# Sums of two weight matrices taken by ScalarE between its exponentials, in place of VectorE

## The chip, the cores and the metric

The kernel runs on one core of a Trainium2 chip. The metric is the time of the device for one execution, in microseconds, as a median of several runs. Lower is better. PE is the matrix engine (TensorE), DVE is VectorE, ACT is ScalarE, POOL is GpSimd, SP is the engine that issues most transfers.

## What is computed

A cross attention followed by a feed-forward layer with quantized weights, for 2048 tokens of width 256, with a context of 1601 rows. The attention has 4 heads of width 64; keys are the context and the tokens. The part that the change touches is the size of the feed-forward weights:

```python
def weight_quant(w):
    scale = 1.0 / jnp.clip(jnp.mean(jnp.abs(w)), 1e-05)
    return jnp.clip(jnp.round(w * scale), -1, 1) / scale
...
h = bit_linear(x, w1)          # w1: 1024 x 256
h = depthwise_conv1d(h.transpose(0, 2, 1), conv_w, conv_b)
h = jax.nn.silu(h.transpose(0, 2, 1))
return bit_linear(h, w2)       # w2: 256 x 1024
```

The mean of |w| over each matrix is needed before its weights can be rounded.

## The kernel before

Each engine has its own instruction stream, written out by hand, and the streams meet in semaphores. For the lengths of this case each engine runs a straight program (no loops), with `nq` = 5.

After the projections the attention runs in 8 units (4 chunks of 512 tokens, 2 pairs of heads). A unit has `nq` = 5 quads, and a quad has four tiles `j` of 128 keys. For each tile PE makes the scores of two heads (`score`, 6 matmuls, line 1684) in one of two PSUM buffers `sc`, ACT takes the exponential of 128x1024 numbers into `prob` (`exponential`, line 1296), DVE takes the part that 16 bits leave out (`remainder`, line 721), and PE multiplies both with the values (`values`, lines 1701 to 1703) into `heads`. Within a quad PE runs: scores 2 and 3, values 0 and 1, scores 0 and 1 of the next quad, values 2 and 3. So half a quad is a pair of score products and then the value products of the pair before. Score `j` overwrites the buffer of tile `j - 2`, so it waits for that exponential (`exp_done`); values `j` wait for the remainder (`rest_ready`).

At the end of a unit DVE inverts the row sums and weighs the heads (`sums_inverted`, `heads_weighed`) before PE may start the values of the next unit.

The weights `w1` and `w2` are loaded by SP (lines 423 and 424) into `w1raw` (a part of `xs`) and `w2raw` (a part of `cbuf`), 2048 numbers per partition each. In the first unit DVE sums the sizes of each half of them (`weights_summed`, line 728, four times 128x1024 numbers into a column of `wsum`) between remainders of the third, fourth and fifth quad. PE adds the columns over the partitions (`weights_total`, line 1556, behind the last values of the first unit), DVE makes the mean and its inverse (`weights_mean`) in the first quad of the second unit, and ACT then rounds the weights in four pieces between its exponentials (`weights_rounded`, line 1285).

`arena` is a large scratch tile; the words that the change uses lie in the later `xd`, ahead of its first use there.

Of the kernel before, what the change touches and what calls it, by code (L numbers as in the profile page):

```python
# [7 lines left out]
ALU = mybir.AluOpType  # L8
ACT = mybir.ActivationFunctionType
AX = mybir.AxisListType  # L10
# [6 lines left out]
P = 128  # L17
# [49 lines left out]
def xattn_ffn(  # L67
# [3 lines left out]
    S, D = x.shape[1], x.shape[2]  # L71
# [4 lines left out]
    HID = w1.shape[0]  # L76
# [28 lines left out]
    with es:  # L105
        def sb(name, shape, dt):
            return es.enter_context(nc.sbuf_tensor(name, shape, dt))

        def sem(name):
            return es.enter_context(nc.semaphore(name))  # L110
# [38 lines left out]
        wsum = sb("wsum", [P, 4], F32)  # L149
# [16 lines left out]
        arena = sb("arena", [P, 11268], F32)  # L166
        at = [0]

        def view(words):
            at[0] += words  # L170
            assert at[0] <= arena.shape[1]
            return arena[:, at[0] - words:at[0]]
# [16 lines left out]
        xd0 = at[0]  # L189

        xd = view(KD * 2 * (S + 2) // 2).bitcast(F16).rearrange("p (k e c) -> p k e c", k=KD, e=2)
        y = view(2 * D).rearrange("p (t d) -> p t d", t=2)
        dq16 = view(2 * D).bitcast(F16).rearrange("p (e t d) -> p e t d", e=2, t=2)
        ost = cbuf[:, 0:2 * D].rearrange("p (t d) -> p t d", t=2)
# [14 lines left out]
        w1raw = xs[:, T + J:T + 2 * J, :].rearrange("p j d -> p (j d)")  # L209
        w2raw = cbuf[:, 0:KD * HID]  # L210
# [23 lines left out]
        s = {n: sem(n) for n in names}  # L234
# [70 lines left out]
        def wait(engine, name, value):  # L305

            if not isinstance(value, int) or value > 0:
                engine.wait_ge(s[name] if isinstance(name, str) else name, value)
# [260 lines left out]
        def _(dve):  # L569
            e = nc.vector  # L570
# [138 lines left out]
            def over(low, high, body):  # L709

                if isinstance(high, int):
                    for i in range(low, high):
                        body(i)
                else:
                    with dve.Fori(low, high) as i:
                        body(i)

            def remainder(n, j):

                dve.wait_ge(exp_done[j], n + 1)  # L720
                e.scalar_tensor_tensor(out=rest[:, j, :, :], in0=prob[:, j, :, :], scalar=SHRINK, in1=probh[:, j, :, :],  # L721
                                       op0=ALU.mult, op1=ALU.subtract).then_inc(rest_ready[j], 1)

            def weights_summed(n):

                dve.wait_ge(s["w_ffn"], 32)
                half = (w1raw, w2raw)[n // 2][:, n % 2 * (HID * D // P // 2):(n % 2 + 1) * (HID * D // P // 2)]
                e.tensor_reduce(wsum[:, n:n + 1], half, AX.X, ALU.add, apply_absolute_value=True).then_inc(s["wabs_ready"], 1)

            def weights_clipped(w):  # L730

                src = (w1raw, w2raw)[w]
                dve.wait_ge(s["wround_ready"], 2 * w + 2)
                e.tensor_scalar(src, src, ROUND_HALF - 1.0, ROUND_HALF + 1.0, ALU.max, ALU.min).then_inc(s["wq_ready"], 1)

            def weights_mean():
                dve.wait_ge(s["wsum_ps"], 1)
                step = Chain(dve, s["wmean_step"], 0)
                step(e.tensor_reduce(wmean[:, 2:4], bx[:, 0:4].rearrange("p (w n) -> p w n", w=2), AX.X, ALU.add))
                step(e.tensor_scalar(wmean[:, 0:2], wmean[:, 2:4], 1.0 / (HID * D), QUANT_EPS, ALU.mult, ALU.max))  # L740
                e.reciprocal(wmean[:, 2:4], wmean[:, 0:2]).then_inc(s["wmean_ready"], 2)

                dve.wait_ge(s["w_rest"], 64)
                e.tensor_scalar(cw[:, :, :], cw[:, :, :], wmean[:, 0:1], None, ALU.mult)

            def remainders(n):
                for j in range(QUAD):
                    remainder(n, j)
# [3 lines left out]
            def sums_inverted(v):  # L752
                dve.wait_ge(s["out_ready"], v + 1)
                e.reciprocal(rec[:, :, :], wide[:, :, :, DH]).then_inc(s["rec_step"], 1)

            def heads_weighed(v, c, hp):
                dst = att[:, bass.ds(c * SUB, SUB), hp * 2 * DH:(hp + 1) * 2 * DH].rearrange("p s (e d) -> p e s d", e=2)
                dve.wait_ge(s["rec_step"], v + 1)
                settle(v)
                for eh in range(2):  # L760
                    last = e.tensor_tensor(dst[:, eh, :, :], wide[:, eh, :, 0:DH],  # L761
                                           rec[:, eh, :].rearrange("p (s a) -> p s a", a=1).to_broadcast([P, SUB, DH]), ALU.mult)
                last.then_inc(s["heads_done"], 1)
# [117 lines left out]

            def first_two_units(nq):

                over(1, nq - 3, remainders)
                for q in range(3):
                    remainder(nq - 3 + q, 0)
                    weights_summed(q)
                    remainder(nq - 3 + q, 1)
                    remainder(nq - 3 + q, 2)
                    if q == 2:  # L890
                        weights_summed(3)
                    remainder(nq - 3 + q, 3)
                remainder(nq, 0)
                sums_inverted(0)
                heads_weighed(0, 0, 0)
                remainder(nq, 1)
                weights_mean()
                remainder(nq, 2)
                remainder(nq, 3)
                remainders(nq + 1)  # L900
                for w in range(2):
                    remainder(nq + 2 + w, 0)
                    remainder(nq + 2 + w, 1)
                    weights_clipped(w)
                    remainder(nq + 2 + w, 2)
                    remainder(nq + 2 + w, 3)
                over(4, nq, lambda i: remainders(nq + i))
                e.memset(xd[:, :, :, 0:1], 0.0)
                e.memset(xd[:, :, :, S + 1:S + 2], 0.0).then_inc(s["pad_done"], 1)
# [197 lines left out]
            with dve.Else():  # L1107
                nq = quads
# [5 lines left out]
                with dve.Else():  # L1114
# [7 lines left out]
                    for hp in range(HP):  # L1122
                        with dve.Fori(0, T) as t:
# [3 lines left out]
                            for eh in range(2):  # L1127
                                m = (t + hp * T) * 2 + eh
                                e.memset(largest_score[:, 0:1], -3e38).then_inc(s["max_step"], 1)
                                with dve.Fori(0, nq) as i:  # L1130
                                    n = nq * m + i
# [52 lines left out]
        def _(act):  # L1184
            a_ = nc.scalar
# [80 lines left out]
            def over(low, high, body):  # L1266

                if isinstance(high, int):
                    for i in range(low, high):
                        body(i)  # L1270
                else:
                    with act.Fori(low, high) as i:
                        body(i)

            def last_high(nq):
# [2 lines left out]
                settle(nq)  # L1278
                a_.activation(kk[:, :, bass.ds(nq * 4 - 4, 2), 0, :], pk_late[0].rearrange("p t g c -> p g t c"), ACT.Copy).then_inc(s["kh_ready"], 1)

            def weights_rounded(w, half):

                src = (w1raw, w2raw)[w][:, half * (HID * D // P // 2):(half + 1) * (HID * D // P // 2)]
                act.wait_ge(s["wmean_ready"], 2)
                a_.activation(src, src, ACT.Identity, scale=wmean[:, 2 + w:3 + w], bias=shifts[:, 0:1]).then_inc(s["wround_ready"], 1)
# [7 lines left out]
            def exponential(n, i, j):  # L1293
                act.wait_ge(scores_ready[j], n + 1)
                settle(n)
                a_.activation(prob[:, j, :, :], sc[(j + 1) % 2][:, :, :], ACT.Exp, bias=kb[:, bass.ds(i * QUAD + j, 1)]).then_inc(exp_done[j], 1)  # L1296

            def exponentials(n, i):
                for j in range(QUAD):
                    exponential(n, i, j)  # L1300
# [12 lines left out]

            def first_two_units(nq):

                over(1, nq, lambda i: exponentials(i, i))
                exponentials(nq, 0)
                weights_rounded(0, 0)
                exponential(nq + 1, 1, 0)
                exponential(nq + 1, 1, 1)  # L1320
                weights_rounded(0, 1)
                exponential(nq + 1, 1, 2)
                weights_rounded(1, 0)
                exponential(nq + 1, 1, 3)
                weights_rounded(1, 1)
                over(2, nq - 2, lambda i: exponentials(nq + i, i))
                for w in range(2):
                    exponential(nq * 2 - 2 + w, nq - 2 + w, 0)
                    exponential(nq * 2 - 2 + w, nq - 2 + w, 1)
                    weights_t(w, 0)  # L1330
                    exponential(nq * 2 - 2 + w, nq - 2 + w, 2)
                    exponential(nq * 2 - 2 + w, nq - 2 + w, 3)
                    weights_t(w, 1)
# [141 lines left out]
            with act.Else():  # L1475
                nq = quads
# [496 lines left out]
```

## Time and profile before

| | |
|---|---|
| median of 3 runs | 440.6 us (440.17 to 441.19) |
| the profiled execution, its own time | 440.44 us |
| span of the profiled execution | 438.6 us |
| PE busy | 406.9 us (93%) |
| DVE busy | 380.7 us (87%) |
| ACT busy | 310.1 us (71%) |
| POOL busy | 86.0 us (20%) |
| mean granted clock of PE | 0.995 |

All rows are from this one execution. Times within it count from the start of the span. The busy time of PE counts pipelined matmuls as modelled, so a busy PE need not be PE at its peak. "Idle before" is the time for which the engine stood still ahead of an instruction, with what released it.

### The profile page before, as it was taken

Reading aid. Unit: us, or ns where it says so; the run is one execution under the profiler, and the core shown is the slowest. Engines: PE = TensorE matmul, PEld = TensorE weight load, DVE = VectorE, ACT = ScalarE, POOL = GpSimd, SP = SyncE. Lnnn points to the kernel's source line nnn. Section 1 sums busy time; section 2 is a strip of 40 time slices with the busy share of each in tenths; the row PEclk is TensorE's granted clock in tenths of the full one; section 3 lists DMA queues with packets and bytes.
Section 4 is the critical chain, followed back from the end, with each engine's and each line's share of the span. In section 5 each row is a group of like instructions: output and inputs, shape, how many; then the busy total and the mean of one; then the engine's idle time right before and its main releaser. Section 6 shows DMA issues by size and latency. Waiting matters only on the chain.

```text
span 438.6 us, 13812 instructions
## 1 busy us (share of the span) xinstructions
PE 406.9 (93%) x5914; PEld 275.8 (63%) x5914; DVE 380.7 (87%) x602; ACT 310.1 (71%) x359; POOL 86.0 (20%) x115
## 2 busy tenths in 40 slices
PE   1999997799999999999999999999999988899985
PEld 1666675466667666666666666676666744576663
DVE  4789987989987889879879889889879899999994
ACT  2456777576888756766766767667766689999984
POOL 2175554940000120020120020111001010221200
PEclk9999999999999999999999999999999998999999
DMA  7702000612111111211211111111101000001002
GB/s 225 214 1 73 1 1 1 226 42 73 39 50 39 63 39 40 73 37 39 67 33 51 61 39 49 64 39 37 51 25 52 1 1 0 2 26 48 25 25 78
DMA packets 27587, 22.51 MB, mean 51 GB/s; under 512 B 7232, under 2 KB 27268, under 8 KB 27524
## 3 DMA queue, kind: packets, MB, share of 16 engines
q1 hardware_dynamic: 26112, 21.59, 15.3%
q8 instruction: 48, 0.79, 0.8%
q10 hardware_dynamic: 1412, 0.01, 0.2%
q14 instruction: 15, 0.12, 0.1%
HBM read 6.91 MB, written 2.10 MB: 21 GB/s over the span
## 4 chain that ended last, share of the span: by engine, by line
PE 52%; DVE 28%; ACT 13%; issue 3%; DMA 3%; ACTq 0%; DVEq 0%; POOL 0%; SPq 0%
DVE arena L721 16%; PE sc L1684 13%; PE heads L1701 6%; PE heads L1702 4%; PE heads L1703 4%; PE heads L1510 4%; ACT arena L1296 4%; PE sc L1521 3%; ACT qq L1372 3%; PE by L1589 2%; PE bx L1521 2%; ACT qq L1380 2%; PE by L1521 2%; PE sc L1788 2%; DMA lng<-in_L_xattn_ln_x_b 2%
## 5 line engine op out<-in xcount | busy, mean ns | idle before, releaser
L1296 ACT ACTIVATE arena<-sc,kb 128x1024 f32<-128x1024 f32 x160 | 169.7, 1112 | 73.4 <-PE sc L1684 73.3
L721 DVE SCALAR_TENSOR_TENSOR arena<-arena 128x1024 bf16<-128x1024 f32 x160 | 193.7, 1242 | 28.3 <-ACT arena L1296 27.3
L1701 PEld LDWEIGHTS heads<-v,arena 128*128 128x128 bf16 x1280 | 117.0, 97 | 40.8 <-issue 28.3
L1701 PE MATMUL heads<-v,arena 128*128 128x65 f16 x1280 | 130.6, 194 | 4.9 <-DVE arena L721 4.6
L1702 PE MATMUL heads<-v,arena 128*128 128x64 f16 x1280 | 129.7, 195 | 0.0
L1703 PE MATMUL heads<-v,arena 128*128 128x65 f16 x1280 | 129.1, 192 | 0.0
L1684 PE MATMUL sc<-qs,kst 64*128 64x512 f16 x960 | 118.0, 378 | 2.3 <-DVE kk L663 1.5
L1702 PEld LDWEIGHTS heads<-v,arena 128*128 128x128 bf16 x1280 | 118.8, 97 | 0.1
L1703 PEld LDWEIGHTS heads<-v,arena 128*128 128x128 bf16 x1280 | 118.8, 99 | 0.0
L1684 PEld LDWEIGHTS sc<-qs,kst 64*128 64x128 f16 x960 | 40.1, 94 | 48.2 <-issue 5.0
L518 POOL TENSOR_SCALAR frs<-fmv 128x2 f32<-128x2 f32 x8 | 7.9, 990 | 150.9 <-DVE fmv L795 150.9
L499 POOL TENSOR_TENSOR ss<-ss,halves 128x16 f32<-128x16 f32 (+1 forms) x10 | 27.4, 2737 | 26.1 <-DVE ss L641 26.1
L1788 PE MATMUL sc<-arena,w1t 128*128 128x512 f16 x88 | 23.2, 388 | 2.3 <-DVE kk L932 2.1
L512 POOL COPY cbuf<-xs 128x512 f32 x6 | 6.0, 1006 | 91.0 <-DVE xs L761 91.0
L1510 PE MATMUL heads<-arena 128*128 128x256 f32 x80 | 20.9, 407 | 1.9 <-ACT arena L1214 1.2
L1510 PEld LDWEIGHTS heads<-arena 128*128 128x128 f32 x80 | 15.6, 204 | 5.4 <-ACT arena L1214 2.5
L1521 PE MATMUL sc<-arena 128*128 128x512 f32 (+1 forms) x40 | 16.3, 550 | 0.0
L1788 PEld LDWEIGHTS sc<-arena,w1t 128*128 128x128 f16 x88 | 8.0, 99 | 11.3 <-issue 5.4
L1225 ACT ACTIVATE kk<-heads 128x512 f16<-128x512 f32 x8 | 4.8, 597 | 14.4 <-PE sc L1535 14.2
L1350 ACT ACTIVATE kk<-sc,cb,cw 128x512 f32<-128x512 f32 x17 | 13.1, 784 | 2.1 <-PE sc L1788 1.9
L1845 PE MATMUL by<-w2t,qq 128*128 128x256 f16 x112 | 14.5, 272 | 0.1
L656 DVE TENSOR_TENSOR arena<-arena,ss 128x512 f32<-128x512 f32 (+1 forms) x20 | 12.5, 665 | 1.8 <-issue 1.0
(213 smaller groups left out, 586.7 us busy)
## 6 DMA issues: line engine op xcount, KB each, us to landing
kst<-kk SPq DMA_DIRECT2D x80, 128.0 KB, 2.0
xs<-in_x SPq DMA_DIRECT2D x8, 256.0 KB, 5.3
qs<-qq SPq DMA_DIRECT2D x16, 128.0 KB, 2.0
out<-cbuf SPq DMA_DIRECT2D x7, 256.0 KB, 2.1
xs<-in_ctx SPq DMA_DIRECT2D x6, 256.0 KB, 6.3
xs<-in_L_ffn_w SPq DMA_DIRECT2D x1, 1024.0 KB, 5.8
cbuf<-in_L_ffn_w SPq DMA_DIRECT2D x1, 1024.0 KB, 9.2
arena<-in_L_xattn_W_kv SPq DMA_DIRECT2D x2, 256.0 KB, 4.8
```

Of the source, the lines that this page charges most:

```text
L499: g.tensor_tensor(f[2], f[0], halves[:, :].rearrange("p (t g) -> p t g", t=2)[:, :, g0:], ALU.pow).then_inc(s["rms_ready"], 1)
L721: e.scalar_tensor_tensor(out=rest[:, j, :, :], in0=prob[:, j, :, :], scalar=SHRINK, in1=probh[:, j, :, :], op0=ALU.mult, op1=ALU.subtract) ...
L1296: a_.activation(prob[:, j, :, :], sc[(j + 1) % 2][:, :, :], ACT.Exp, bias=kb[:, bass.ds(i * QUAD + j, 1)]).then_inc(exp_done[j], 1)
L1372: a_.activation(uf[t % 2], ut[turned(n, t)], ACT.Identity, scale=fu[:, 2, t:t + 1], bias=shifts[:, 0:1]).then_inc(s["uf_ready"], 1)
L1510: last = t_.matmul(pv[:, t, :, :].rearrange("p h d -> p (h d)"), lnt[par][:, k, t, :], wqkv[:, k, 2 * INNER:3 * INNER], start=(k == 0), st ...
L1521: last = t_.matmul(pqk[par][t][:, c0:2 * INNER], lnt[par][:, k, t, :], wqkv[:, k, c0:2 * INNER], start=(k == 0), stop=(k == KD - 1))
L1684: last = t_.matmul(sc[(j + 1) % 2][:, eh, :], kst[rows, j // 2, j % 2, k_, :], qs[rows, hp, q_, :], start=(r == 0), stop=(r == 2 and not s ...
L1701: t_.matmul(o, hi, row[:, 0:OW], start=first and sub == 0, stop=False, skip_group_check=True)
L1702: t_.matmul(o[:, 0:DH], hi, row[:, OW:VW], start=False, stop=False, skip_group_check=True)
L1703: mm = t_.matmul(o, lo, row[:, 0:OW], start=False, stop=last_tile, skip_group_check=True)
L1788: last = t_.matmul(hb[m % 3], w1t[:, k, j * P:(j + 1) * P], xd[:, k, w, n * FB + 1:n * FB + 1 + FB], start=(q == 0), stop=(q == 3))
L1845: last = t_.matmul(product_bank(n, t), uq[t % 2][:, j * P:(j + 1) * P], w2t[:, j, :], start=(j == 0), stop=(j == J - 1))
```

## The change

The four sums move from DVE to ACT. On DVE, `first_two_units` runs its remainders without them. On ACT, `weights_summed` is an activation with the function `Abs` whose results go to a scratch `sizes` (1024 words per partition) and whose sum along the row goes to the column of `wsum`. It waits for both weights and for the sum before it. The first stands behind the four exponentials of the third quad, the next between the pairs of the fourth quad, the third behind that quad, and the fourth between the pairs of the fifth.

```diff
+        sizes = arena[:, xd0 + 5 * P * 4:xd0 + 5 * P * 4 + HID * D // P // 2]
...
-            def weights_summed(n):
-
-                dve.wait_ge(s["w_ffn"], 32)
-                half = (w1raw, w2raw)[n // 2][:, n % 2 * (HID * D // P // 2):(n % 2 + 1) * (HID * D // P // 2)]
-                e.tensor_reduce(wsum[:, n:n + 1], half, AX.X, ALU.add, apply_absolute_value=True).then_inc(s["wabs_ready"], 1)
...
             def first_two_units(nq):
 
-                over(1, nq - 3, remainders)
-                for q in range(3):
-                    remainder(nq - 3 + q, 0)
-                    weights_summed(q)
-                    remainder(nq - 3 + q, 1)
-                    remainder(nq - 3 + q, 2)
-                    if q == 2:
-                        weights_summed(3)
-                    remainder(nq - 3 + q, 3)
+                over(1, nq, remainders)
...
+            def weights_summed(n):
+
+                act.wait_ge(s["w_ffn"], 32)
+                wait(act, "wabs_ready", n)
+                half = (w1raw, w2raw)[n // 2][:, n % 2 * (HID * D // P // 2):(n % 2 + 1) * (HID * D // P // 2)]
+                a_.activation(sizes, half, ACT.Abs, accum_out=wsum[:, n:n + 1]).then_inc(s["wabs_ready"], 1)
+
...
             def first_two_units(nq):
 
-                over(1, nq, lambda i: exponentials(i, i))
+                over(1, nq - 3, lambda i: exponentials(i, i))
+                exponentials(nq - 3, nq - 3)
+                weights_summed(0)
+                exponential(nq - 2, nq - 2, 0)
+                exponential(nq - 2, nq - 2, 1)
+                weights_summed(1)
+                exponential(nq - 2, nq - 2, 2)
+                exponential(nq - 2, nq - 2, 3)
+                weights_summed(2)
+                exponential(nq - 1, nq - 1, 0)
+                exponential(nq - 1, nq - 1, 1)
+                weights_summed(3)
+                exponential(nq - 1, nq - 1, 2)
+                exponential(nq - 1, nq - 1, 3)
                 exponentials(nq, 0)
```

## Rows read from the trace of the kernel before

**Rows 1.** The page, span and part 1: busy time, share of span, instructions.

```profile
span 438.6 us, 13812 instructions
...
PE 406.9 (93%) x5914; PEld 275.8 (63%) x5914; DVE 380.7 (87%) x602; ACT 310.1 (71%) x359; POOL 86.0 (20%) x115
```

**Rows 2.** Windows view, stretch 89 to 113: length, busy time, clock, DMA.

```profile
89.00:113.00 24.00, 22.80 (x441) 15.23 (x439) 22.40 (x22) 15.09 (x15) 3.83 (x3) 1.00 0.18 58
```

**Rows 3.** Timeline of PE without value products: start, length, instruction, idle before.

```profile
92.37 1.47 PE L1684 MATMUL sc<-qs,kst 64*128 64x512 f16 x12
95.89 1.47 PE L1684 MATMUL sc<-qs,kst 64*128 64x512 f16 x12
98.88 1.47 PE L1684 MATMUL sc<-qs,kst 64*128 64x512 f16 x12
102.29 1.47 PE L1684 MATMUL sc<-qs,kst 64*128 64x512 f16 x12
105.27 1.47 PE L1684 MATMUL sc<-qs,kst 64*128 64x512 f16 x12
108.69 1.47 PE L1684 MATMUL sc<-qs,kst 64*128 64x512 f16 x12
111.99 0.36 PE L1556 MATMUL bx<-wsum,ones 128*128 128x4 f32 x2
112.28 1.47 PE L1684 MATMUL sc<-qs,kst 64*128 64x512 f16 x12
...
121.22 0.82 PE L1684 MATMUL sc<-qs,kst 64*128 64x512 f16 x6
122.72 0.82 PE L1684 MATMUL sc<-qs,kst 64*128 64x512 f16 x6 [0.67 <-ACT arena L1296]
```

**Rows 4.** Timeline of DVE around the first sum.

```profile
91.40 1.32 DVE L721 SCALAR_TENSOR_TENSOR arena<-arena 128x1024 bf16<-128x1024 f32 x1 [0.29 <-ACT arena L1296]
92.65 1.21 DVE L728 TENSOR_REDUCE wsum<-xs 128x1 f32<-128x1024 f32 x1
...
97.90 1.23 DVE L721 SCALAR_TENSOR_TENSOR arena<-arena 128x1024 bf16<-128x1024 f32 x1 [0.64 <-ACT arena L1296]
```

**Rows 5.** Chain of waits around the first sum: start, length, what.

```profile
92.73 1.13 DVE wsum L728
...
95.05 0.20 PE heads L1701
```

**Rows 6.** Groups by line: line, engine, operation, shapes, count; busy us, mean ns.

```profile
L728 DVE TENSOR_REDUCE wsum<-xs 128x1 f32<-128x1024 f32 x2 | 2.4, 1210 | 0.0
...
L1221 ACT ACTIVATE arena<-arena 128x1024 f32<-128x1024 f32 x8 | 8.5, 1057 | 0.3
...
L1409 ACT ACT_TABLE_LOAD x1 | 1.3, 1283 | 0.0
...
L1192 ACT ACTIVATE largest_score<-halves 128x1 f32<-128x1 f32 x1 | 0.2, 203 | 0.0
```

**Rows 7.** Timeline of ACT in the feed-forward layer.

```profile
400.69 1.10 ACT L1361 ACTIVATE v<-v 128x1024 f32<-128x1024 f32 x1
401.63 0.82 ACT L1350 ACTIVATE kk<-sc,cb,cw 128x512 f32<-128x512 f32 x1
```

**Rows 8.** Timeline of ACT in the first two units.

```profile
90.25 2.12 ACT L1296 ACTIVATE arena<-sc,kb 128x1024 f32<-128x1024 f32 x2 [1.00 <-PE sc L1684]
...
116.28 2.11 ACT L1296 ACTIVATE arena<-sc,kb 128x1024 f32<-128x1024 f32 x2
118.28 1.25 ACT L1285 ACTIVATE xs<-xs,shifts,wmean 128x1024 f32<-128x1024 f32 x1
...
121.54 1.12 ACT L1296 ACTIVATE arena<-sc,kb 128x1024 f32<-128x1024 f32 x1
```

**Rows 9.** Timeline of SP's queue (issue), and the page, part 6 (us to landing).

```profile
79.80 0.65 SPq L424 DMA_DIRECT2D cbuf<-in_L_ffn_w  x1
...
cbuf<-in_L_ffn_w SPq DMA_DIRECT2D x1, 1024.0 KB, 9.2
```

## The prediction

> **What bounds the kernel now.** I read the page first, then the stretch that the change touches. The page gives a span of 438.6 us with PE busy 93% of it and DVE 87% [rows 1]; over the stretch from 89 to 113 us, in which the four sums run, PE is busy 22.80 of 24.00 us, DVE 22.40, ACT 15.09, at a granted clock of 1.00 (that is, the 2.4 GHz level) [rows 2]. Shares do not say which of PE and DVE is late, so the next view is PE's timeline, line L1684 alone: these are the pairs of score products, and one pair starts each half quad [rows 3]. The reader is to look at the distances between starts. Where nothing is added, a half quad lasts 2.98 us: 105.27 less 102.29, and 112.28 to 121.22 is three of them (8.94 / 3). 98.88 less 95.89 gives 2.99. Where a sum stands, it is longer: 92.37 to 95.89 is 3.52, 98.88 to 102.29 is 3.41, 105.27 to 108.69 is 3.42, and 108.69 to 111.99 (the product of the sums, which follows the last value product) is 3.30.
>
> So the sums cost the end 0.54 + 0.43 + 0.44 + 0.32 = 1.73 us in all. That they are the cause is seen on DVE: the remainder at 91.40 is followed by the sum at 92.65, and the next remainder waits behind that [rows 4]; the chain of waits goes through the sum for 1.13 and, behind one more remainder, comes to PE at 95.05 [rows 5]. Note that the chain charges 1.13 us to each sum, 4.5 us in all, while only 1.73 can come off: without the sum DVE would have been idle before the next exponential (the 0.64 us ahead of 97.90 in rows 4 is such a gap), and PE's own 2.98 is late next.
>
> **What is taken from DVE.** Four reductions of 128x1024, of 1210 ns each [rows 6]. They go and nothing replaces them; the remainder behind each moves up by 1.13 us and PE falls back to its 2.98. This is a gain of 1.73 us if ACT keeps pace, and it cannot be more, since PE's own work in these halves does not change. What follows is moved with it: the last score pair of the unit, the heads' weighing and the mean of the weights all hang on the end of the value products, in the same order as before, and behind them PE runs its three halves of 2.98 up to 121.22 [rows 3]. I see no transfer or fixed date behind the sums that would hold the start of that stretch back.
>
> **What is put on ACT.** Four activations (absolute value, f32, 128x1024, SBUF to SBUF, immediate operands) with a sum along the row. The trace has no such sum, so its price is bounded. The nearest row of the body is the square of the first stage, the same shape, also SBUF to SBUF and without pointer operands: 1057 ns [rows 6]. Next to another activation part of that is overlapped: the Silu of the same shape that starts at 400.69 is followed at 401.63, 0.94 us later [rows 7]. The sum must also be read out, as one number per partition. From below this is 0 (it could be part of the body). The nearest row for a separate step is the activation of 128x1, 203 ns [rows 6]; from above I allow twice that, 0.40. So one block holds ACT for 0.94 to 1.46 us. I take 1.06 + 0.20 = 1.26, the body without its overlap, because a total can only be read when the last element is in.
>
> Now the room. Two exponentials in a row hold ACT for 2.00 us (116.28, followed at 118.28) [rows 8], so a half quad of 2.98 leaves 0.98. Each block of 1.26 therefore makes ACT 0.28 later than PE, and since the four blocks stand in four successive half quads (behind the pair that ends the third quad, and then behind every pair up to the first of the fifth), this adds up: 0.28, 0.56, 0.84, 1.12. What stands behind a block on ACT is the next pair of exponentials; waiting for these are DVE's remainders, and PE, whose next score pair overwrites the bank that the exponential reads.
>
> How much lateness PE can take is worked out from the rows too. The pair of exponentials at 90.25 lasts 2.12 and ends at 92.37 [rows 8], just when PE starts the pair of score products that reuses the banks; the second product, which needs the second exponential, starts about 0.65 later (1.47 for twelve matmuls less 0.82 for six) [rows 3]. This is a cushion of 0.65. The kernel before has a place to test it: the rounding of the weights, the activations of line L1285, which also stand between exponentials. The exponential at 121.54 [rows 8] would have started at 120.06 without them (the pair's score products start two halves after 112.28, at 118.24; 0.82 for the first product, 1.00 for the exponential ahead), so it is 1.48 late; the six matmuls behind it start at 122.72 in place of 121.22 + 0.65 = 121.87 [rows 3], 0.85 late. 1.48 less 0.85 is a cushion of 0.63, which I take. DVE's remainders have more room (they are wanted by the value products, behind the scores).
>
> So PE loses 1.12 - 0.63 = 0.49 us of the 1.73, and the change gives 1.24. By the bounds: at 1.14 or less per block PE loses 0.01 or nothing (gain 1.73); at 1.46 it loses 1.92 - 0.63 = 1.29 (gain 0.44). In the half quads after the fourth block ACT has 0.98 spare each time and is level again when its roundings begin.
>
> A rule of the Trainium skill speaks against this change: the page "ScalarE: Activation LUTs", section "Rules for kernel authors", would leave simple work such as maximum, addition and multiplication to VectorE, as the faster engine per element (it states up to about 3 times, in bf16). Here the f32 rows say 1057 ns on ACT against 1210 ns on DVE, so I do not follow it in the sum; it stands as a rival.
>
> **The waits.** ACT now waits for both weights. The second transfer is issued at 79.80 and such a one takes 9.2 us [rows 9], so it is there at 89.0; the first block asks about 95.3. If it were late, all exponentials would stand behind it, one for one. The wait for the previous sum is for ACT's own instruction of a half quad earlier and costs nothing. PE's product of the sums waits for the fourth sum, which is ready by 107 and wanted at about 111. The scratch that the activation writes is read by nobody, and the next writer of those words is DVE's padding at the end of the second unit: no wait. No DMA is moved.
>
> **Rivals.**
> 1. ACT is no faster at this than DVE: 1.21 for the body, and 0.20 for the read-out, 1.41 per block. Lateness 1.72, PE loses 1.09, gain 0.64: 440.0 us. For it: no row shows such a sum. Against it: the square's 1057 ns. The rule named above would end here.
> 2. Absolute value needs another activation table than the exponential, so each block is a load there and a load back. Place: between the exponentials of the third to fifth quad. Price: a load is 1283 ns [rows 6], so the block is 1.26 + 2.57 = 3.83; lateness 4 x (3.83 - 0.98) = 11.40, less the cushion 10.77, less the 1.73 gained: 9.0 slower, 449.6 us. It turns to a loss from 1.57 us per block on (4 x 0.59 - 0.63 = 1.73), which a read-out of over 0.50 would also reach. Against it: square and rounding already run between exponentials and the view by line and form has two loads in the whole trace, at the start and ahead of the Silu (the latter stands in rows 6). The Trainium skill bears on this ("ScalarE: Activation LUTs", section "Table sets: the hidden batching unit"): it counts the absolute value among the functions that every set holds, and puts a switch at about 2.7 us with its drain; by that price, an estimate, this rival would come out some 11 us later still.
> 3. The gain goes lost: PE, now back at 2.98, finds the staged keys or the heads' weighing late, and 440.6 stays. Against it: the same keys are staged for the three halves of 2.98 from 112.28 to 121.22 without a wait, and the weighing follows the value products as before.
>
> **How the numbers follow.** The profiled execution took 440.44 us (span 438.6 and 1.8 around it), 0.2 less than the median of 440.6. Less 1.24 it would be 439.2, and the median 439.4, my forecast. A run of the kernel varied by 1.0 between three. A difference of under about 0.2% (0.9 us) can't be told from none. Forecast (block of 1.14 to 1.34, gain 0.9 to 1.7): 0.68. Rival 1: 0.19; rival 3: 0.07; together no change, 0.26. Rival 2 or a read-out over 0.50: 0.06, slower. The range takes in the whole gain of 1.73 with 0.4 for the runs, 438.4, and the gain of 0.44 with 0.3 for them, 440.5.
>
> **What would show it.** Right: no reduction on DVE between 89 and 113; score pairs 2.98 apart up to the third block, then two or three distances stretched by some 0.2 to 0.3 with PE waiting for ACT, where before it waited for DVE; ACT without a gap from the first block to the fourth; the rounding of the weights starting about 1.2 us earlier and the rest shifted by as much. Wrong: a block far from 1.26 (the step that is least certain), a table load among the exponentials, stretched distances ahead of the third block, or a stage behind 121 that takes back the shift.

## The result and the profile after

The changed kernel took 439.73 us against 440.85 us for the kernel before (medians of 20 runs each), a ratio of 0.9971 with a 95% interval of [0.9959, 0.9983]. By that ratio it is 1.28 us less, with an interval of 0.75 to 1.81. The forecast was 1.2 us less (439.4 from 440.6). The profiled execution took 438.76 us, with a span of 436.6. Two executions of the kernel before, timed beside later kernels, took 576 and 665 us at mean granted clocks of 0.66 and 0.57; the ratios leave them out.

The page of the changed kernel, span and part 1, beside [rows 1]:

```profile
span 436.6 us, 13819 instructions
...
PE 406.0 (93%) x5914; PEld 275.4 (63%) x5914; DVE 377.0 (86%) x598; ACT 313.9 (72%) x367; POOL 86.1 (20%) x115
```

DVE lost four instructions, ACT gained eight: each sum is two instructions there. The windows view of the changed kernel over the same stretch as [rows 2]:

```profile
89.00:113.00 24.00, 24.00 (x486) 16.42 (x483) 20.41 (x23) 20.63 (x25) 3.93 (x3) 1.00 0.17 58
```

PE went from 22.80 of 24.00 us to 24.00, at the same clock of 1.00. DVE fell to 20.41 and ACT rose from 15.09 to 20.63. PE's timeline in the changed kernel, the score pairs again (start, length, instruction, idle before), answers to [rows 3]:

```profile
92.33 1.47 PE L1691 MATMUL sc<-qs,kst 64*128 64x512 f16 x12
95.31 1.47 PE L1691 MATMUL sc<-qs,kst 64*128 64x512 f16 x12
98.29 1.47 PE L1691 MATMUL sc<-qs,kst 64*128 64x512 f16 x12
...
101.27 1.47 PE L1691 MATMUL sc<-qs,kst 64*128 64x512 f16 x12
104.25 1.47 PE L1691 MATMUL sc<-qs,kst 64*128 64x512 f16 x12
107.23 1.47 PE L1691 MATMUL sc<-qs,kst 64*128 64x512 f16 x12
110.11 0.36 PE L1563 MATMUL bx<-wsum,ones 128*128 128x4 f32 x2
110.41 0.82 PE L1691 MATMUL sc<-qs,kst 64*128 64x512 f16 x6
...
119.37 0.82 PE L1691 MATMUL sc<-qs,kst 64*128 64x512 f16 x6
120.85 0.82 PE L1691 MATMUL sc<-qs,kst 64*128 64x512 f16 x6 [0.66 <-ACT arena L1290]
```

Every distance up to 107.23 is 2.98 us: PE waits neither for DVE nor for ACT there. The product of the sums stands 17.78 us behind the pair of the third quad (92.33 to 110.11), where it stood 19.62 behind it before (92.37 to 111.99). ACT's timeline in the changed kernel, which answers to [rows 8], shows why ACT did not become late:

```profile
93.19 2.12 ACT L1290 ACTIVATE arena<-sc,kb 128x1024 f32<-128x1024 f32 x2 [0.86 <-PE sc L1691]
95.20 1.06 ACT L1273 ACTIVATE arena<-xs 128x1024 f32<-128x1024 f32 x1
96.15 0.20 ACT L1273 ACTIVATION_READ_ACCUMULATOR arena<-xs 128x1 f32 x1
96.24 2.12 ACT L1290 ACTIVATE arena<-sc,kb 128x1024 f32<-128x1024 f32 x2
98.23 1.07 ACT L1273 ACTIVATE arena<-xs 128x1024 f32<-128x1024 f32 x1
...
105.34 2.16 ACT L1290 ACTIVATE arena<-sc,kb 128x1024 f32<-128x1024 f32 x2
108.09 2.12 ACT L1290 ACTIVATE arena<-sc,kb 128x1024 f32<-128x1024 f32 x2 [0.59 <-PE sc L1691]
...
113.28 1.23 ACT L1279 ACTIVATE xs<-xs,shifts,wmean 128x1024 f32<-128x1024 f32 x1
```

The body lasts 1.06 us, the read-out 0.20, but the read-out starts 0.95 after the body and the next exponential 0.09 after the read-out: one block holds ACT for 1.04 us (95.20 to 96.24), against a room of 0.98. ACT is without a gap up to 105.34 and idle again by 108.09. The first rounding of the weights starts at 113.28. ACT's timeline of the kernel before has it at 115.15:

```profile
115.15 1.24 ACT L1285 ACTIVATE xs<-xs,shifts,wmean 128x1024 f32<-128x1024 f32 x1
```

The last mark that I use below is the clipping of the first weights on DVE, the 128x2048 instruction. In the kernel before and in the changed one:

```profile
127.11 1.22 DVE L734 TENSOR_SCALAR xs<-xs 128x2048 f32<-128x2048 f32 x1
```

```profile
125.24 1.22 DVE L729 TENSOR_SCALAR xs<-xs 128x2048 f32<-128x2048 f32 x1
```

From the third quad's score pair to that mark it is 34.74 us before (92.37 to 127.11) and 32.91 after (92.33 to 125.24): 1.83 us less. What lies behind it up to the end of the span is nearly the same, 311.49 and 311.36.

### The profile page after: what moved, and what is told of

It reads as the page before. It is cut to its first block, busy times and chain, and to the rows that moved or that the text cites. A ratio compares the mean times of both kernels' runs of the same rounds, so it can differ in the third digit from the quotient of the medians.

```text
span 436.6 us, 13819 instructions
## 1 busy us (share of the span) xinstructions
PE 406.0 (93%) x5914; PEld 275.4 (63%) x5914; DVE 377.0 (86%) x598; ACT 313.9 (72%) x367; POOL 86.1 (20%) x115
## 4 chain that ended last, share of the span: by engine, by line
PE 56%; DVE 25%; ACT 12%; issue 3%; DMA 2%; ACTq 0%; DVEq 0%; POOL 0%
PE sc L1691 14%; DVE arena L722 14%; PE heads L1708 7%; PE heads L1709 5%; PE heads L1710 5%; PE heads L1517 4%; ACT arena L1290 3%; PE sc L1528 3%; ACT qq L1379 3%; PE by L1596 2%; ACT qq L1387 2%; PE bx L1528 2%; PE by L1528 2%; PE sc L1795 2%; DMA lng<-in_L_xattn_ln_x_b 2%
```

## The experiments

The kernels below are compared with the kernel before by time and by the distance just named, called the middle part. A block is one sum on ACT, body and read-out together; the cushion is the lateness of ACT that PE can take without loss. The two theories at the start: the whole 1.83 us is the real gain of the change and ACT's blocks are covered by the cushion, or the forecast's own sum holds, in which the blocks cost PE half a microsecond, and one trace hides it.

### Neither engine sums

```diff
+            e.memset(wsum[:, 0:2], 32.0)
+            e.memset(wsum[:, 2:4], 16.0).then_inc(s["wabs_ready"], 4)
...
             def weights_rounded(w, half):
...
+                act.wait_ge(s["w_ffn"], 32)
                 act.wait_ge(s["wmean_ready"], 2)
...
-                weights_summed(0)
...
-                weights_summed(1)
...
-                weights_summed(2)
...
-                weights_summed(3)
```

> Leaves out the four sums on both engines; the columns of the sums are set to constants (32 and 16), so the weights are rounded with a slightly different mean. The measure within a trace is the distance from the start of the first pair of score products of the third quad to the start of the clipping of the first weights on DVE: 34.74 us in the kernel before (92.37 to 127.11), 32.91 in the changed one (92.33 to 125.24). Theory of the cushion (a block holds ACT for 1.04 us against a room of 0.98, so PE takes the 0.24 of the four blocks without loss): 32.9 here as well, all score pairs 2.98 apart, and a time equal to the changed kernel's, 1.3 to 1.9 us under the kernel before. Rival, the sum of the forecast (the blocks cost PE about half a microsecond, and the one profiled execution of the changed kernel hides it): the time is 0.5 us or more under the changed kernel's, and the distance is under 32.9.

Measured: 32.91 us (92.46 to 125.37), ratio 0.9975 [0.9959, 0.9991]. With no sum anywhere the middle part is as long as with the four on ACT, to the hundredth. So the blocks on ACT cost PE nothing, and the removal from DVE is the whole gain. The rival falls by the trace. The times (0.9975 here, 0.9971 for the changed kernel) agree with that, but their intervals, taken together, leave 0.9 us to either side, and could not tell half a microsecond from none.

### The blocks on ACT alone

```diff
+        wsum2 = sb("wsum2", [P, 4], F32)
...
+                a_.activation(sizes, half, ACT.Abs, accum_out=wsum2[:, n:n + 1]).then_inc(s["wabs2"], 1)
```

> The kernel before with its sums on DVE kept, and the four blocks on ACT added at the places of the change (into columns that nobody reads). Theory of the cushion: DVE still stretches each of the four halves to 3.4 to 3.5 us, so ACT has 1.4 to 1.5 us of room for a block of 1.04 and the blocks cost nothing: 34.7 us from the third quad to the clipping, and the time of the kernel before within 0.3 us. Rival (the blocks cost PE half a microsecond by themselves): 35.2, and 0.5 us slower than before.

Measured: 34.66 us (92.47 to 127.13), ratio 1.0003 [0.9989, 1.0017]. Adding the blocks to the kernel before costs nothing (34.66 against 34.74). Its timeline of ACT shows the room: behind the first block, as behind the third, ACT even waits for PE. The second and the fourth block stand in half quads that DVE does not stretch (95.89 to 98.88 and 102.30 to 105.28 on PE), and there the exponentials follow without a gap; so not all four had the 1.4 us of room that was expected.

```profile
95.34 1.06 ACT L1288 ACTIVATE arena<-xs 128x1024 f32<-128x1024 f32 x1
96.29 0.20 ACT L1288 ACTIVATION_READ_ACCUMULATOR arena<-xs 128x1 f32 x1
96.76 2.12 ACT L1305 ACTIVATE arena<-sc,kb 128x1024 f32<-128x1024 f32 x2 [0.27 <-PE sc L1706]
```

### Half a block more, and twice the block

These two make the blocks longer than the room, to see whether lateness adds up and where the cushion ends.

```diff
+                a_.activation(sizes2[:, 0:4 * P], half[:, 0:4 * P], ACT.Abs)
                 a_.activation(sizes, half, ACT.Abs, accum_out=wsum[:, n:n + 1]).then_inc(s["wabs_ready"], 1)
```

> The changed kernel with one more activation of 128x512 (absolute value, no sum) ahead of each of the four sums, into a scratch of its own; about 0.48 us more per block (two activations of that size follow each other by 0.48 at 17.95 us of the trace before), so 1.52 per block. Theory of the cushion: lateness 4 x (1.52 - 0.98) = 2.16, less 0.63: PE loses 1.5 us, 34.4 us from the third quad to the clipping, and the time is near that of the kernel before (0.1 to 0.4 us under it). Rival without a cushion (PE loses all of the lateness): 35.1. Rival in which the lateness doesn't add up over the four blocks (0.54 each time, under the cushion): 32.9, and the time of the changed kernel.

Measured: 34.66 us (92.89 to 127.55), ratio 1.0002 [0.9989, 1.0015]. The timeline of ACT gives the block, 1.56 us (95.76 to 97.32):

```profile
95.76 0.63 ACT L1274 ACTIVATE arena<-xs 128x512 f32<-128x512 f32 x1
96.28 1.06 ACT L1275 ACTIVATE arena<-xs 128x1024 f32<-128x1024 f32 x1
97.23 0.20 ACT L1275 ACTIVATION_READ_ACCUMULATOR arena<-xs 128x1 f32 x1
97.32 2.12 ACT L1292 ACTIVATE arena<-sc,kb 128x1024 f32<-128x1024 f32 x2
```

PE's timeline of the same kernel shows where the cushion ends:

```profile
98.85 1.47 PE L1693 MATMUL sc<-qs,kst 64*128 64x512 f16 x12
102.14 1.74 PE L1693 MATMUL sc<-qs,kst 64*128 64x512 f16 x12 [0.24 <-ACT arena L1292]
105.71 1.52 PE L1693 MATMUL sc<-qs,kst 64*128 64x512 f16 x10 [0.25 <-ACT arena L1292]
```

Lateness is 4 x (1.56 - 0.98) = 2.32, and PE lost 34.66 - 32.91 = 1.75: a cushion of 0.57. The pair at 98.85 is the first that needs exponentials from behind a block (those at 97.32), and it is still on time, 2.98 behind the pair ahead; the next one, at 102.14, is late. So lateness does add up, and the cushion is there once. This block also is the forecast's point of no gain: 1.57 us per block were to give the time of the kernel before.

```diff
+                a_.activation(sizes2, half, ACT.Abs, accum_out=wsum2[:, n:n + 1])
                 a_.activation(sizes, half, ACT.Abs, accum_out=wsum[:, n:n + 1]).then_inc(s["wabs_ready"], 1)
```

> The changed kernel with each sum made twice on ACT, the first into a column that nobody reads: 2.08 us per block. Theory of the cushion: lateness 4 x (2.08 - 0.98) = 4.40, less 0.63: PE loses 3.8 us, 36.7 us from the third quad to the clipping, 1.9 us slower than the kernel before by the trace. Without a cushion: 37.3. With a cushion that is there anew for each block: 4 x (1.10 - 0.63) = 1.9, 34.8.

Measured: 36.73 us (92.28 to 129.01), ratio 1.0081 [1.0055, 1.0106]. Each block lasts 2.08 us (the first 95.15 to 97.23). Lateness of 4 x (2.08 - 0.98) = 4.40 less a loss of 36.73 - 32.91 = 3.82 is a cushion of 0.58, the same again. By time it is 3.6 us slower than the kernel before (2.4 to 4.7), by the middle part 1.99; the span of its profiled execution, 440.6, stands 2.0 over that of the kernel before. The spans of its six executions reach from 440.5 to 443.6 us, and the account of the size and the last section come back to such differences.

### Half a sum on DVE

```diff
-                e.tensor_reduce(wsum[:, n:n + 1], half, AX.X, ALU.add, apply_absolute_value=True).then_inc(s["wabs_ready"], 1)
+                e.tensor_reduce(wsum[:, n:n + 1], half[:, 0:4 * P], AX.X, ALU.add, apply_absolute_value=True).then_inc(s["wabs_ready"], 1)
```

> The kernel before, where each of the four sums on DVE reads only the first half of its numbers (128x512 in place of 128x1024), so that half of the weights are left out of the mean. Theory: DVE has 2.98 - 2.27 = 0.71 us of room in a half quad, a reduction of that size takes about 0.61 up to the next instruction, so it is hidden whole and the gain is that of the change: 32.9 us from the third quad to the clipping, 1.3 to 1.9 us under the kernel before. Rival (each instruction between two remainders delays what stands behind it by its own length, so that half a reduction gives half of the gain): 33.8 us, 0.7 to 0.9 us under the kernel before.

Measured: 32.98 us (92.31 to 125.29), ratio 0.9978 [0.9963, 0.9992]. This kernel leaves half of the weights out of each sum. A reduction of half the size stays on DVE and costs the end almost nothing, 0.07 us. Timeline of DVE in this kernel:

```profile
97.38 1.23 DVE L721 SCALAR_TENSOR_TENSOR arena<-arena 128x1024 bf16<-128x1024 f32 x1 [0.64 <-ACT arena L1296]
98.52 0.68 DVE L728 TENSOR_REDUCE wsum<-xs 128x1 f32<-128x512 f32 x1
99.11 1.21 DVE L721 SCALAR_TENSOR_TENSOR arena<-arena 128x1024 bf16<-128x1024 f32 x1
```

It holds DVE for 0.59 us (98.52 to 99.11), under the gap of 0.64 to 0.71 that DVE has in a half quad. So what the sums cost was what stood out over that gap. The rival (half a reduction, half the gain) would have given 33.8.

### The changed kernel again

> The changed kernel as it is, beside the others on the same chip. Theory of the cushion: 32.9 us from the third quad to the clipping in this execution too, score pairs 2.98 apart in all four halves, and 1.3 to 1.9 us under the kernel before. Rival (the forecast's sum holds in most executions): PE waits for ACT in the last halves, and 33.2 us or more.

Measured: 32.91 us (93.44 to 126.35), ratio 0.9976 [0.9955, 0.9996], pairs 2.98 apart. Two more traces of it:

> The changed kernel once more, for its trace: which of its stretches makes its time vary by 2 us and more from run to run. Parts: from the start to the third quad's score pair (92.3 and 93.4 us in the two traces so far), from there to the clipping (32.91 in both), and the rest (311.4 in both; 314.1 in the run without sums, where the granted clock was 0.50 from 364 to 370 us). Theory: the middle part is 32.9 again, and whatever the time differs by lies in the first part or, with a lower granted clock between 358 and 376, in the last. Rival (the blocks on ACT vary): the middle part differs by 0.3 or more.

> As the run before it, a further trace of the changed kernel: 32.9 in the middle by the theory; a time above 439.5 goes with a first part over 93 or a last part over 312.

The parts in five traces, in us (first: start to the third quad's score pair; rest: the clipping to the end of the span):

| | time | first | middle | rest |
|---|---|---|---|---|
| before | 440.44 | 92.37 | 34.74 | 311.49 |
| changed | 438.76 | 92.33 | 32.91 | 311.36 |
| changed, again | 439.96 | 93.44 | 32.91 | 311.45 |
| changed, third | 439.52 | 92.18 | 32.91 | 312.31 |
| changed, fourth | 437.92 | 91.72 | 32.90 | 311.08 |

The middle part doesn't vary. The times differ by 2 us because the first part varies by 1.7 and the rest by 1.2. The two times over 439.5 go, as expected, with a first part over 93 (again) and a rest over 312 (third); the rival (the blocks vary) falls.

### The roundings spread

The same arithmetic says where ACT costs PE time in the changed kernel: the roundings of the weights, four of 1.13 us, one behind each of two pairs of exponentials and then one behind each of two single ones, with PE waiting 0.66 us at 120.85. Spread as the sums are, one in each of four half quads, their lateness is 4 x 0.15 = 0.60.

```diff
                 exponential(nq + 1, 1, 2)
+                exponential(nq + 1, 1, 3)
                 weights_rounded(1, 0)
-                exponential(nq + 1, 1, 3)
+                exponential(nq + 2, 2, 0)
+                exponential(nq + 2, 2, 1)
                 weights_rounded(1, 1)
-                over(2, nq - 2, lambda i: exponentials(nq + i, i))
+                exponential(nq + 2, 2, 2)
+                exponential(nq + 2, 2, 3)
+                over(3, nq - 2, lambda i: exponentials(nq + i, i))
```

> The changed kernel with the four roundings of the weights on ACT spread over four half quads in a row (the third behind the last pair of the second quad of the second unit, the fourth behind the first pair of the next quad) in place of one, one and two between single tiles. A rounding holds ACT for 1.13 us. Theory of the cushion: lateness 4 x (1.13 - 0.98) = 0.60, just under 0.63, so the 0.83 us that PE loses there (two score pairs 3.81 apart in place of 2.98, 119.37 to 123.18 in the changed kernel) goes: 32.0 to 32.1 us from the third quad to the clipping, and a time 0.8 us under the changed kernel's. Rival (the loss there is set by DVE's clipping or another wait, not by the roundings): 32.9 and no change against the changed kernel.

> The changed kernel with the roundings spread, timed once more for a narrower interval. By its trace it should stand 1.83 + 1.13 = 2.96 us under the kernel before (34.74 to 31.78 from the third quad to the clipping), a ratio of 0.9933; by the times of the changed kernel, which stood 1.3 us under rather than 1.8, some 2.4 (0.9945).

Measured: 31.78 us in both traces (92.59 to 124.37, 91.81 to 123.59), ratios 0.9936 [0.9914, 0.9959] and 0.9941 [0.9918, 0.9964]. PE's timeline in this kernel:

```profile
119.63 1.47 PE L1695 MATMUL sc<-qs,kst 64*128 64x512 f16 x12
122.61 1.47 PE L1695 MATMUL sc<-qs,kst 64*128 64x512 f16 x12
125.59 1.49 PE L1695 MATMUL sc<-qs,kst 64*128 64x512 f16 x12
```

The wait for ACT is gone, and the distances are 2.98 here too. The gain over the changed kernel in the middle part is 1.13, where I had counted 0.83 and expected 32.0 to 32.1. PE's timeline of the changed kernel, and the pair of the spread one that answers to its last line, show what was missing:

```profile
123.18 1.62 PE L1691 MATMUL sc<-qs,kst 64*128 64x512 f16 x12
126.32 1.47 PE L1691 MATMUL sc<-qs,kst 64*128 64x512 f16 x12
130.52 1.47 PE L1691 MATMUL sc<-qs,kst 64*128 64x512 f16 x12
```

```profile
129.66 1.47 PE L1695 MATMUL sc<-qs,kst 64*128 64x512 f16 x12
```

Behind the late pair the next distance is 3.14 (another 0.16), and the one after it 4.20 against 4.07 in the spread kernel (125.59 to 129.66, another 0.13). From the third quad's pair to this one it is 38.19 and 37.07 us: PE keeps 1.12 of the gain behind the mark. This version beats both: some 2.6 to 2.8 us under the kernel before by time.

On the kernel before, with its sums on DVE:

> The kernel before, with its sums on DVE, and the roundings alone spread as above. If the two are independent, 34.74 - 1.13 = 33.6 us from the third quad to the clipping and 1.1 us under the kernel before (0.9974). Rival (the sums on DVE leave the unit's end late, so that the mean, not ACT, sets the roundings and spreading them is worth less): over 34.

Measured: 33.74 us (93.51 to 127.25), ratio 0.9979 [0.996, 0.9999]. The roundings save 1.00 here against 1.13 there, so the two edits are nearly independent, and the rival (over 34) falls.

## Why the prediction came out as it did

**What bounds.** This step held in its mechanism: the sums on DVE were the wait, and PE at 2.98 us came next. The size was a little off. The four terms were read as 0.54 + 0.43 + 0.44 + 0.32 = 1.73; the middle part gave 1.83. The last term was too small: without a sum the product of the sums starts 2.88 us behind its score pair (107.23 to 110.11), not 2.98 as I took, so it is 3.30 - 2.88 = 0.42. "It cannot be more" was wrong by 0.10.

**The block on ACT.** This is the step that failed. The forecast put it at 1.26, "the body without its overlap, because a total can only be read when the last element is in". The body's size was right (1062 ns mean against the square's 1057), and the read-out is an instruction of its own of about the size assumed:

```profile
L1273 ACT ACTIVATE arena<-cbuf 128x1024 f32<-128x1024 f32 x2 | 2.2, 1089 | 0.0
L1273 ACT ACTIVATE arena<-xs 128x1024 f32<-128x1024 f32 x2 | 2.1, 1062 | 0.0
...
L1273 ACT ACTIVATION_READ_ACCUMULATOR arena<-cbuf 128x1 f32 x2 | 0.5, 235 | 0.0
L1273 ACT ACTIVATION_READ_ACCUMULATOR arena<-xs 128x1 f32 x2 | 0.4, 206 | 0.0
```

(Groups by line of the changed kernel: count, busy us, mean ns.) But both overlaps that I had ruled out are there: the read-out starts 0.95 after the body, as the next instruction after a Silu did [rows 7], and the exponential follows 0.09 later. So a block is 1.04, lateness 4 x 0.06 = 0.24, and PE loses nothing in place of 0.49. The two or three stretched distances with PE waiting for ACT, which were to show the forecast right, did not come. 1.04 lies within the bounds given; I took a value from their dearer half on a reason that no row supported.

**The cushion.** 0.63 was forecast; the two kernels with longer blocks give 0.57 and 0.58, and both the adding up and the single use of the cushion are as forecast.

**The size.** So the stage gained 1.83 and not 1.24, and the time nevertheless moved by 1.28, with an interval that reaches to 1.81. That the forecast lies near this is luck: it put the gain of the stage 0.59 us too low, and something outside the stage took about as much away. The kernel without sums (0.9975) and the second timing of the changed kernel (0.9976) also stand some 1.1 us under the kernel before, with intervals that reach to 1.8 and 2.0. A good part of what is missing lies outside the span, that is, outside the time from the first to the last instruction. In the table the time exceeds the three parts by 1.84 us in the kernel before, and by 2.12 to 2.22 in the four traces of the changed kernel. The recorded runs say the same: time less span is 1.82 us in 67 executions of the kernel before (1.76 to 1.91) and 2.17 in 32 of the changed kernel (2.10 to 2.25), 0.35 more. It goes with the removal of the sums from DVE and not with the blocks: with the blocks added and the sums kept it is 1.82, with the smaller sums on DVE 1.82, with longer blocks and without sums on DVE 2.14 to 2.20. (The kernel without any sum scatters from 1.84 to 2.48.) No trace shows what this time is, and its cause stays open. So of the 1.83 us some 1.5 should come off the time. The spans themselves are 1.44 us shorter on average (437.55 against 438.99, with a standard error of 0.2), which the scatter does not tell from 1.83. The spread kernel fits better: 2.96 less 0.35 is 2.61, and by time it stood 2.6 and 2.8 under the kernel before.

**The waits and the rivals.** Neither weight was late, and the product of the sums found the fourth sum ready. Rival 1 falls: 1.04 us on ACT against the 1.13 that a sum held DVE [rows 5]. The rule of the Trainium skill that speaks against the change ("ScalarE: Activation LUTs", section "Rules for kernel authors") gives its figure for bf16. For this f32 sum the trace has it the other way: 1062 ns on ACT, 1210 on DVE [rows 6]. ACT also had the longer gap, 0.98 us against 0.64 to 0.71. Rival 2 falls: the view by line of the changed kernel has the same two table loads, at the start and ahead of the Silu (below), in agreement with the Trainium skill ("ScalarE: Activation LUTs", section "Table sets: the hidden batching unit"), which counts the absolute value among the functions of every set. Rival 3 falls: the pairs behind the product of the sums followed at 2.98 to 3.00, with no wait for keys or weighing, and the roundings started 1.87 us earlier.

```profile
L1179 ACT ACT_TABLE_LOAD x1 | 1.3, 1283 | 2.8 <-issue 2.8
L1416 ACT ACT_TABLE_LOAD x1 | 1.3, 1283 | 0.0
```

## What to carry to other kernels

In this pipeline an instruction between two others cost only what stood out over its engine's gap. On ACT, lateness over that gap added up from one period to the next, and PE paid what exceeded one cushion. So compare, for each engine, its length with the gap (here 1.13 against 0.64 to 0.71 on DVE, 1.04 against 0.98 on ACT) and count how many periods in a row it stands in. The chain of waits names the right instruction but not its price: it charged 4.5 us to sums that cost 1.83. Spread what an engine has to do in addition evenly over the periods: the roundings gave another 1.13 us of the middle part by that alone.

## What was not expected

The sum's read-out overlaps its own body by 0.11 us (1.06 less 0.95). And the scatter of the times has a place: in the early feed-forward layer, where PE waits for DVE's taps, the granted clock falls in some executions, and in some of them for longer than in others. Windows view of the stretches from 358 to 364 and from 364 to 370 us in the kernel before:

```profile
358.00:364.00 6.00, 3.54 (x13) 1.05 (x12) 5.95 (x17) 5.15 (x10) 0.93 (x2) 0.85 0.00 0
364.00:370.00 6.00, 4.71 (x59) 2.91 (x59) 5.96 (x16) 5.68 (x10) 0.00 (x0) 0.87 0.00 0
```

The second stretch in the fourth trace of the changed kernel and in its third, and both in the kernel without sums:

```profile
364.00:370.00 6.00, 4.88 (x60) 3.19 (x60) 5.93 (x12) 5.59 (x9) 0.00 (x0) 1.00 0.00 0
```

```profile
364.00:370.00 6.00, 5.10 (x60) 3.75 (x58) 5.31 (x11) 4.34 (x8) 0.00 (x0) 0.57 0.00 0
```

```profile
358.00:364.00 6.00, 3.79 (x13) 1.12 (x14) 5.96 (x17) 5.24 (x11) 0.64 (x1) 0.87 0.00 0
364.00:370.00 6.00, 5.11 (x57) 3.77 (x57) 5.62 (x11) 4.35 (x7) 0.00 (x0) 0.50 0.00 0
```

The column behind POOL's is the clock: 1.00 is the level of 2.4 GHz, 0.50 that of 1.2. In the fourth trace the clock does not fall: its mean over the whole span is 1.000. In the kernel without sums PE was busy for 3.79 of 6.00 us in the stretch ahead. The rest of the span is 311.49 us in the kernel before, 311.08 in the fourth trace, 312.31 in the third, and 314.13 in the kernel without sums (439.5 less 125.37), so that one execution of the kernel without sums took 441.39 us although its middle part was the short one. Four of 32 timed runs of the changed kernel had a mean clock of 0.986 (441.0 to 441.7 us). None of the 67 compared runs of the kernel before went under 0.99, but eight of them stood at 0.990 (441.8 to 442.2 us), about the same share. Whether the change makes such runs longer or more likely is not shown.
